# The first projection ahead of the statistics, the spread ahead of the fourth, and VectorE's normalisation two products sooner

**Profile.** The page is one execution under the profiler, slowest core; times in us unless marked ns, Lnnn a source line. Parts: engine busy times, 40 slices in busy tenths (PEclk is TensorE's granted clock), DMA queues, the critical chain, the costliest instruction groups (busy, mean ns, idle before and its releaser), DMA issues.

```text
span 2909.1 us, 31449 instructions
## 1 busy us (share of the span) xinstructions
PE 2155.7 (74%) x9514; PEld 1158.8 (40%) x9514; DVE 1624.3 (56%) x1950; ACT 571.6 (20%) x641; POOL 360.7 (12%) x311
## 2 busy tenths in 40 slices
PE   2778888887147687798875887888714878779887
PEld 1733333333023333386462333333302333338746
DVE  7527998898401111758283699988850111175815
ACT  0213333334000000200112333333310000020011
POOL 0020000000200000314013000000020000031412
PEclk9879899998568888899997999999956888989999
DMA  9241554445897776402161132233389766640211
GB/s 279 102 147 30 111 113 102 98 98 98 165 139 130 146 122 115 141 29 95 56 144 44 31 52 49 49 51 54 54 156 146 136 137 130 116 141 30 92 47 47
DMA packets 624222, 292.51 MB, mean 101 GB/s; under 512 B 466979, under 2 KB 572451, under 8 KB 620425
## 3 DMA queue, kind: packets, MB, share of 16 engines
q1 hardware_dynamic: 507065, 205.93, 33.0%
q0 software_dynamic: 16400, 57.16, 7.3%
q10 hardware_dynamic: 100672, 28.38, 6.7%
HBM read 190.83 MB, written 129.41 MB: 110 GB/s over the span
## 4 chain that ended last, share of the span: by engine, by line
PE 45%; DVE 25%; issue 12%; DMA 6%; SPq 4%; ACT 3%; ACTq 2%; POOL 1%; DVEq 0%; POOLq 0%
PE ps L1272 10%; PE ps L1248 8%; PE ps L1148 8%; PE ps L1133 7%; PE ps L1177 7%; DVE R L1594 5%; DMA R<-cell_d 4%; DVE R L1589 3%; ACTq L400 2%; SPq L567 2%; SPq L432 2%; DVE R L1582 2%; DVE R L1531 2%; DVE R L1552 1%; ACT R L851 1%
## 5 line engine op out<-in xcount | busy, mean ns | idle before, releaser
L1636 DVE SCALAR_TENSOR_TENSOR H<-ps,chan_sb,H 128x512 f32 x64 | 48.2, 753 | 673.4 <-PE ps L1148 673.4
L1272 PE MATMUL ps<-R 128*128 128x256 f32 x1728 | 378.9, 381 | 22.6 <-DVEq L1783 22.6
L1177 PE MATMUL ps<-R 110*32 110x176 f32 (+4 forms) x4096 | 278.8, 435 | 125.0 <-DMA R<-cell_d 124.9
L1272 PEld LDWEIGHTS ps<-R 128*128 128x128 f32 x1728 | 329.7, 191 | 72.8 <-DVEq L1783 23.8
L1133 PE MATMUL ps<-R 128*128 128x432 f32 x512 | 216.9, 587 | 99.5 <-ACT R L851 99.5
L1097 PE MATMUL ps<-H,R 128*128 (+1 forms) x576 | 254.5, 601 | 34.2 <-POOL R L667 34.2
L1248 PE MATMUL ps<-H,R 128*128 x512 | 230.8, 612 | 55.1 <-issue 29.3
L1589 DVE TENSOR_TENSOR R<-R 128x1600 f32<-128x1600 f32 x144 | 261.2, 1823 | 4.4
L1594 DVE TENSOR_TENSOR R<-R 128x1600 f32<-128x1600 f32 x144 | 262.0, 1820 | 0.5
L1177 PEld LDWEIGHTS ps<-R 110*32 110x32 f32 (+1 forms) x4096 | 150.3, 135 | 265.7 <-DMA R<-cell_d 131.3
L1121 PE MATMUL ps<-R 128*128 128x512 f32 x512 | 235.2, 602 | 0.0
(11 more groups left out here) (192 smaller groups left out, 2098.3 us busy)
## 6 DMA issues: line engine op xcount, KB each, us to landing
cell_d<-zero_d SPq DMA_DIRECT2D x18, 1568.0 KB, 11.7
cell_d<-R SPq DMA_DIRECT2D x420, 56.0 KB, 3.2
R<-proj_d SPq DMA_DIRECT2D x128, 176.0 KB
R<-cell_d SPq DMA_DIRECT2D x416, 49.0 KB
R<-cell_d ACTq DMA_DIRECT2D x416, 49.0 KB
proj_d<-R SPq DMA_DIRECT2D x134, 128.0 KB, 2.2
H<-in_x SPq DMA_DIRECT2D x8, 2048.0 KB, 22.2
om_d<-R SPq DMA_DIRECT2D x16, 864.0 KB, 3.5
```

The costliest lines, as they stand in the source:

```text
L1177: ins = pe.matmul(ps[j * GC:(j + 1) * GC, ct, :].rearrange("p (b f) -> p b f", b=2)[:, :, lo * BLOCK:hi * BLOCK], p_ring[0:rows, k, g * GC ...
L1272: ins = pe.matmul(ps[:, a % 4, half * QPX:(half + 1) * QPX], u[:, at:at + P], v[:, t, :, kx:kx + SIDE], start=(k == 0), stop=(k == 3 * til ...
```

**Timings so far.**

| what | value |
|---|---|
| median of three runs | 2909.47 us |
| the profiled execution's own time | 2910.91 us |
| its span | 2909.1 us |
| PE, DVE, ACT, POOL busy | 74%, 56%, 20%, 12% |
| chain that ended last | PE 45%, DVE 25%, issue 12%, DMA 6% |
| L1589, product of tents, x144 | 261.2 us, 1823 ns each |
| L1594, sum into the cells, x144 | 262.0 us, 1820 ns each |
| L1133, offsets and masks, x512 | 216.9 us, 587 ns each |
| L1121, projection, x512 | 235.2 us, 602 ns each |

**Computes.**

```python
x1 = depthwise_conv_3x3(inp) + dw_b
mu = x1.mean(-1, keepdims=True)
var = ((x1 - mu) ** 2).mean(-1, keepdims=True)
x1 = (x1 - mu) / sqrt(var + 1e-5) * ln_g + ln_b
x1 = gelu(x1)
offset = x1 @ off_w + off_b
mask = softmax((x1 @ mask_w + mask_b).reshape(N, H, W, G, P), -1)   # 16 groups, 9 points
xproj = inp @ in_w + in_b                 # sampled later, with weights made of offset and mask
```

**Change tried.** Four parts change. ScalarE copies a chunk's pixels (`flat`) at the start of the chunk before, no longer between the squares and the statistics; it empties projection 0 before it squares the mean and projection 3 after Gelu. TensorE does projection 0 before the statistics and projection 3 after the spread (`ps[:, 6]`); the projections swap their two PSUM banks, and TensorE waits for all four to be emptied before the next depthwise convolution. VectorE does variances, centring and normalising at points 2, 3 and 4 of the nine, before at 4, 5 and 6.

```diff
--- before.py
+++ after.py
@@ -834,24 +834,34 @@
                     act.activation(ge, y, ACT.Square).then_inc(y2_done, 1)
 
 
+                    def projected(k):
+                        act.wait_ge(xp_ps, led(TILES * cg + k + 1))
+
+                        act.wait_ge(xp_out[k % 2], led(cg * (16 * TILES) + 32 * (k // 2)))
+                        act.activation(xp[:, k % 2, :], ps[:, (k + 1) % 2, :], ACT.Copy).then_inc(xp_sb, 1)
+
+                    projected(0)
+                    act.wait_ge(stat_ps, cg + 1)
+                    act.activation(diag, ps[:, 2, 0:PX], ACT.Square).then_inc(musq_done, 1)
+                    projected(1)
+                    projected(2)
+                    act.wait_ge(ln_done, led(cg + 1))
+                    for t in range(CT):
+                        act.activation(y[:, t, :], ge[:, t, :], ACT.Gelu,
+                                       bias=chan_sb[:, t, 11:12], scale=chan_sb[:, t, 10:11]).then_inc(gelu_done, 1)
+                    projected(3)
+
+                def flat(c, cg):
+
                     act.wait_ge(xp_ps, led(TILES * cg))
                     for t in range(CT):
                         ins = act.activation(hc[:, t, :].rearrange("p (y x) -> p y x", y=ROWS),
                                              H4[:, t, bass.ds(c * ROWS + 1, ROWS), 1:SIDE + 1], ACT.Copy)
                     ins.then_inc(hc_ready, 1)
-                    act.wait_ge(stat_ps, cg + 1)
-                    act.activation(diag, ps[:, 2, 0:PX], ACT.Square).then_inc(musq_done, 1)
-                    for k in range(TILES):
-                        act.wait_ge(xp_ps, led(TILES * cg + k + 1))
-
-                        act.wait_ge(xp_out[k % 2], led(cg * (16 * TILES) + 32 * (k // 2)))
-                        act.activation(xp[:, k % 2, :], ps[:, k % 2, :], ACT.Copy).then_inc(xp_sb, 1)
-                    act.wait_ge(ln_done, led(cg + 1))
-                    for t in range(CT):
-                        act.activation(y[:, t, :], ge[:, t, :], ACT.Gelu,
-                                       bias=chan_sb[:, t, 11:12], scale=chan_sb[:, t, 10:11]).then_inc(gelu_done, 1)
 
                 def cells(c, cg, last):
+                    if not last:
+                        flat(c + 1, cg + 1)
 
 
                     act.wait_ge(om_ready, led(cg + 1))
@@ -868,6 +878,9 @@
                     if not last:
                         head(c + 1, cg + 1)
 
+                act.wait_ge(h_act, 2 * (2 * n + 1))
+                act.wait_ge(h_dve, 2 * (2 * n + 1))
+                flat(0, n * CHUNKS)
                 head(0, n * CHUNKS)
                 with act.Fori(0, CHUNKS - 1) as c:
                     chain.enter(c, NEAR)
@@ -1104,6 +1117,16 @@
 
                 def cells(c, cg, last):
 
+                    def projection(k):
+                        pe.wait_ge(xp_sb, cg * TILES + (k + 1))
+                        bank = ps[:, (k + 1) % 2, :]
+                        for t in range(CT):
+                            pe.matmul(bank, hc[:, t, k * P:(k + 1) * P], in_w_sb[:, t, :],
+                                      start=(t == 0), stop=False)
+                        pe.matmul(bank, one_w[0:1, :], in_b_sb[0:1, :], start=False, stop=True).then_inc(xp_ps, 1)
+
+                    pe.wait_ge(hc_ready, cg + 1)
+                    projection(0)
                     pe.wait_ge(y2_done, cg + 1)
 
                     pe.wait_ge(ln_done, led(cg))
@@ -1112,18 +1135,11 @@
                             ins = pe.matmul(ps[:, bank, 0:PX], mean_w, src[:, t, :], start=(t == 0), stop=(t == CT - 1))
                     ins.then_inc(stat_ps, 1)
 
-                    pe.wait_ge(hc_ready, cg + 1)
-                    for k in range(TILES):
-
-                        pe.wait_ge(xp_sb, cg * TILES + (k + 1))
-                        bank = ps[:, k % 2, :]
-                        for t in range(CT):
-                            pe.matmul(bank, hc[:, t, k * P:(k + 1) * P], in_w_sb[:, t, :],
-                                      start=(t == 0), stop=False)
-                        pe.matmul(bank, one_w[0:1, :], in_b_sb[0:1, :], start=False, stop=True).then_inc(xp_ps, 1)
-
+                    projection(1)
+                    projection(2)
                     pe.wait_ge(diag_ready, cg + 1)
                     pe.matmul(ps[:, 6, 0:PX], one_w, diag, start=True, stop=True).then_inc(rstd_ps, 1)
+                    projection(3)
 
                     pe.wait_ge(gelu_done, cg * CT + CT)
 
@@ -1134,6 +1150,7 @@
                                             start=(t == 0), stop=(t == CT - 1))
                         ins.then_inc(om_ps, 1)
                     if not last:
+                        pe.wait_ge(xp_sb, cg * TILES + (TILES + 2))
                         for t in range(DW_PE):
                             depthwise(c + 1, t)
 
@@ -1596,11 +1613,11 @@
                     product(0)
                     for q in range(POINTS):
 
+                        if not last and q == 2:
+                            variances(cg + 1)
+                        if not last and q == 3:
+                            centre(cg + 1)
                         if not last and q == 4:
-                            variances(cg + 1)
-                        if not last and q == 5:
-                            centre(cg + 1)
-                        if not last and q == 6:
                             normalise_pixels(cg + 1)
                         if q + 1 < POINTS:
                             if q:
```

**Outcome.** Run time went down by 2.7%.

The kernel takes 2828.38 us after the change (median of four runs, 2822.68 to 2838.26), against 2907.78 us before: the ratio is 0.9725, with a 95% interval of 0.9706 to 0.9745. The profiled execution spans 2827.4 us. TensorE has the same work as before: it is busy for 2148.5 us, 2155.7 us before.

What follows compares the result with a forecast made beforehand. The prediction took VectorE to set the pace in the cells stage. Net 4.9 us times 14 chunk changes, 69 us, plus 19 us ahead of the loops made 88 us: 2909 to 2822 us, range 2804 to 2846.

Steps and rivals of the forecast that it cites:

- VectorE's waits for the offset product go: In the cells loop: four more operations, 7.3 us, run behind the normalisation, exceeding the wait of 5.9 us a chunk.
- The statistics (mean and mean of squares) are ready in time: On TensorE in the loop: the projection now ahead takes 4.7 us and fits the 4.60 us idle for the squares.
- VectorE stands 1.0 us at each change of chunk for the cleared buffer: At chunk changes: VectorE arrives 22.8 us after stores begin, clearing takes 23.8 us, so about 1.0 us is lost.
- 19 us ahead of the loops: Ahead of each image's loop: two projections, 9.4 us, no longer stand between statistics and spread; 19 us for both images.
- The sum: Whole kernel: 69 us in the loops and 19 us ahead of them, together 88 us, 2909 to 2822 us.
- The strongest way to a slower kernel: In the loop: late statistics hold VectorE at variances and GpSimd's root, some 7.5 us a chunk, about 2932 us; slower 0.02.

**Why the prediction held, and the term that was mis-sized.**

The main cause is that two moves work together. The first is on VectorE: with LayerNorm's three steps (variances, centring, normalising) two products sooner in VectorE's queue, four more products and sums run while Gelu and the offset product are made, and VectorE's waits for that product in the two loops fall from 82.1 to 0.6 us (all of them, 112.9 and 28.5, less the four ahead of each loop, 30.8 and 27.9 together). The second is on TensorE: the spread, its product that puts the reciprocal root of the variance on all partitions for the normalisation, must stand ahead of the fourth projection, or VectorE waits for it instead. Each alone gives next to nothing: with VectorE's places alone the kernel took 2919.6 us against 2909.9 before, with TensorE's and ScalarE's order alone 2903.6 us, where the first image's loop even grew by 13.3 us; both together 2828.4.

- **VectorE's waits for the offset product go, 83 us in 14 chunks: right.** 81.5 us went. The size is that of the operations moved: with the three steps only one product sooner, the second image's loop shortened by 22.9 us, and with the second product by 8.0 more, where the wait was used up and the clearing began to bind.
- **The statistics (mean and mean of squares) are ready in time, though a projection now stands ahead of them: right, but they were not the step that the loop hangs on.** VectorE has no wait at the variances inside the loop, and the projection fits TensorE's idle time but for 0.24 us (the squares end at 565.11, the statistics begin at 565.35). It is not needed there, though: put back behind the statistics, with the spread still ahead of the fourth projection, the kernel took 2837.0 us and the loops kept their length. What the loop needs is the spread: with VectorE's places moved alone, the normalisation waited for it in every chunk, 4.74 us in a typical one, about the length of one projection (4.68 us between the ends of two), though VectorE's next product needed nothing but VectorE's own earlier results. The Trainium skill, "TensorE: Matmul & The Clock Gate", section "Architectural detail: the array is 16× 32×32, not 1× 128×128", says of ScalarE and VectorE that they are "strict FIFO"; that standstill of 4.74 us agrees. The prediction reckoned with the spread only ahead of the loops; its sum for the loop took for granted that the spread would be there in time, and it was because the change had moved it too. ScalarE's earlier copy of the pixels, the third part of the change, was not tried by itself.
- **VectorE stands 1.0 us at each change of chunk for the cleared buffer (14 us): mis-sized.** The buffer of cell weights is stored, and GpSimd clears it when the stores have landed. The mechanism is right: the wait came, and with VectorE waiting for the clearing only before its first sum the kernel took 2804.7 us. The size is 23.1 us. Into the twelve other chunks it was 1.0 to 2.0 us, mostly 1.3, 16.0 together; in the last chunk of each image 3.4 and 3.7. The prediction took one full chunk for all. The last chunk has no depthwise convolution and no LayerNorm for a next one; VectorE comes to the products 20.3 us after the stores begin (672.26 to 692.53), while the buffer is cleared after 23.6 (695.81).
- **19 us ahead of the loops: right for the wait, somewhat low for the stretch.** The two waits for the spread fell from 25.1 to 6.4 us, by 18.7. The stretch from the first depthwise convolution to the first multiplication of tents became shorter by 13.8 and 9.6 us, together 23.5; the rest of the first image's came from waits for the statistics and the first offset product, 2.0 and 2.5 us shorter, and did not come again in the second.
- **The sum.** The cells stages shortened by 45.7 and 40.6 us (601.20 to 555.55, 606.95 to 566.35), 86.3 against 88 forecast: 62.8 in the loops where 69 were forecast, 23.5 ahead of them where it was 19. The two misses nearly cancel, which is luck. In the loops, 81.5 us of waits gone less 23.1 new make 58.4; 3.6 more lie in the four additions that read the offset product, which take 2.14 to 2.32 us a chunk where they took 2.42 with the waits between them taken off; under 1 us stays open. The spans differ by 81.7, since 4.5 us went the other way in stages that the change doesn't touch. 4.2 of them lie ahead of the first image's stage, which begins at 172.59 us and not at 168.41; in the traces of the other kernels with the new order it begins between 168.2 and 169.2, so it is taken for the scatter of single executions. The median is 6 us above the forecast of 2822.

The strongest way to a slower kernel, VectorE standing at the variances because the statistics come late, did not happen. A close relative did with VectorE's places moved alone: it stood one step later, at the spread, for 4.7 to 6.6 us a chunk where the prediction had put some 7.5 on its own case, and that kernel was 0.4% slower than before.

**What to carry to other kernels.**

Where an engine waits for a product that another engine makes from its own result, move the step that starts the chain forward by as many independent operations as the wait is long; then look at what that step itself needs, because the wait only moves there if its input stands behind other work. Count next which loop becomes the longest: here storing and clearing one buffer held VectorE 1.3 us in most chunks, and a wait put at the first use that needs it gave 23 us more. Take the last turn of a loop by itself, since work that is left out of it no longer covers anything.

**What the runs showed of the hardware that was not expected.**

In the chunk shown, TensorE's slow stretch moved instead of going away. Before, the statistics came after 4.60 us of idling and began slowly; after, they follow a projection without a break, and the spread, after 2.82 us of waiting, is slow. The granted clock of such stretches, first before, then after; columns are the stretch, its length, busy us of PE, PEld, DVE, ACT and POOL, granted clock, DMA share, GB/s:

```profile
...
604.14:606.14 2.00, 2.00 (x4) 0.72 (x3) 2.00 (x2) 0.03 (x1) 0.00 (x0) 0.54 0.00 0
606.14:610.97 4.83, 4.83 (x13) 2.20 (x12) 4.80 (x4) 0.00 (x0) 0.00 (x0) 1.00 0.00 0
...
```

```profile
...
565.35:568.90 3.55, 3.55 (x10) 1.64 (x10) 2.47 (x1) 0.60 (x1) 2.51 (x1) 1.00 0.90 321
...
584.47:586.50 2.03, 2.03 (x3) 0.99 (x4) 2.03 (x1) 0.00 (x0) 0.00 (x0) 0.50 0.21 47
...
```

At 0.50 (1.2 GHz) against 1.00 (2.4 GHz) the spread takes 2.07 us, not 1.12, and the statistics, without their slow start (0.54 from 604.14 to 606.14), fall from 8.83 to 7.13. Neither shows in the loop's time, since VectorE waits for neither there. The Trainium skill, "TensorE: Matmul & The Clock Gate", section "What's actually happening", says that the throttled clock is the default and that activity releases it; these rows agree.

The 28 stores of the cells took longer to issue the closer SyncE's fill of the cell tensor (two transfers of 1568 KB) stood ahead of them: 25.0 us with the fill 4.06 us ahead (TensorE's and ScalarE's order moved alone), 20.4 us with it 7.65 us ahead (LayerNorm's steps only one product sooner), 18.0 us with it 11.3 us ahead (before and after the change). That the fill is the cause was not tried by itself; it rests on the second image, which has no fill: there the stores take 18.3 us in the kernel that took 25.0 in the first.
